# A pre-norm attention and int8 feed-forward kernel: order of the first loads, LayerNorm steps of batch 0, and multiplications of the identity at the start

### What is the reference?

```python
x = x + attn(layernorm(x), wq, bq, wk, bk, wv, bv, wo, bo)   # x: 16 x 512 x 256, float32
x = x + ffn(layernorm(x), rhs)

def layernorm(x, eps=1e-5):
    m, v = mean(x, -1), var(x, -1)
    return (x - m) / sqrt(v + eps)

def attn(x):                       # 16 heads of 16
    q, k, v = heads(x @ wq + bq), heads(x @ wk + bk), heads(x @ wv + bv)
    q, k = rope(q), rope(k)        # rotation by tables cos, sin
    y = softmax(q @ k.T * 16 ** -0.5) @ v
    return merge(y) @ wo + bo

def ffn(x):                        # both sides rounded to int8, scaled by their absolute maxima
    return (int8(x) @ int8(rhs)) * scale_x * scale_rhs
```

### What was edited?

ScalarE issues the four bias columns first and wq, wk, cos and sin behind them. Each of wq and wk has a semaphore of its own. For batch 0, VectorE adds epsilon to the variance, GpSimd takes only the power, and VectorE makes the shift in one instruction (three small GpSimd instructions fall away); the four GpSimd steps stay for the other batches. VectorE permutes wq ahead of the scaling of x and wk behind it, and TensorE waits for each of them by itself. Ahead of the transposes TensorE multiplies the 128x128 bfloat16 identity by itself 72 times, into a PSUM tile that is overwritten later.

```diff
+WARM_UPS = 72
...
 @block.gpsimd
-            scale_and_shift(0, ln1_stats, mv1, ln1, ln1_rstd)
+            pool.wait_ge(first_var, 1)
+            nc.gpsimd.tensor_tensor(ln1[:, 1, :], ln1[:, 0, :], neg_half[:, :], ALU.pow).then_inc(first_rstd, 1)
...
 @block.scalar
-            for n, w in enumerate((wq, wk)):
-                act.dma_start(w_raw[:, n], w.rearrange("(k p) n -> p k n", p=P)).then_inc(weights_loaded, 16)
-            act.dma_start(cos_sb[:, :], cos).then_inc(rope_loaded, 16)
-            act.dma_start(sin_sb[:, :], sin).then_inc(rope_loaded, 16)
             with nc.allow_non_contiguous_dma(reason="biases of 256 numbers, once"):
                 for n, bias in enumerate((bq, bk)):
                     for half in range(2):
                         act.dma_start(bqk[:, half, n:n + 1],
                                       bias.rearrange("(h s d) -> s d h", s=2, d=HALF)[half]).then_inc(rope_loaded, 16)
+            for n, w in enumerate((wq, wk)):
+                act.dma_start(w_raw[:, n], w.rearrange("(k p) n -> p k n", p=P)).then_inc(weights_loaded[n], 16)
+            act.dma_start(cos_sb[:, :], cos).then_inc(rope_loaded, 16)
+            act.dma_start(sin_sb[:, :], sin).then_inc(rope_loaded, 16)
...
 @block.vector
-            dve.wait_ge(weights_loaded, 16 * 2)
-            for n, w in enumerate((wq_sb, wk_sb)):
+            dve.wait_ge(ln1_stats, 1)
+            nc.vector.tensor_scalar(ln1[:, 0, :], mv1[:, :, 1], EPS, 1.0, ALU.add, ALU.mult).then_inc(first_var, 1)
+
+            def permute(n, w):
+                dve.wait_ge(weights_loaded[n], 16)
                 for k in range(KT):
                     for half in range(2):
                         last = nc.vector.tensor_copy(
                             w[:, k, half, :].rearrange("p (d h) -> p d h", h=H),
                             w_raw[:, n, k, :].rearrange("p (h s d) -> p s d h", s=2, d=HALF)[:, half])
-            last.then_inc(wperm_made, 1)
-
-            dve.wait_ge(ln1_rstd, 4)
+                last.then_inc(wperm_made, 1)
+
+            permute(0, wq_sb)
+            dve.wait_ge(first_rstd, 1)
+            nc.vector.scalar_tensor_tensor(out=ln1[:, 3, :], in0=mv1[:, :, 0], scalar=-1.0, in1=ln1[:, 1, :],
+                                           op0=ALU.mult, op1=ALU.mult).then_inc(first_shift, 1)
+            dve.wait_ge(first_shift, 1)
             for n in range(TT):
                 nc.vector.tensor_scalar(xn[:, n, :], xn[:, n, :], ln1[:, 1, n:n + 1], ln1[:, 3, n:n + 1],
                                         ALU.mult, ALU.add).then_inc(first_ln, 1)
+            permute(1, wk_sb)
...
 @block.tensor
             pe.wait_ge(ident_made, 4)
             pe.wait_ge(consts_made, CONSTS)
+
+            for _ in range(WARM_UPS):
+                last = nc.tensor.matmul(shared[:, 0:P], ident16[:, :], ident16[:, :], start=True, stop=True)
             for t in range(TT):
                 pe.wait_ge(first_ln, t + 1)
...
-            pe.wait_ge(wperm_made, 1)
             pe.wait_ge(first_xnT_act, 1)
             for which, w in enumerate((wq_sb, wk_sb)):
+                pe.wait_ge(wperm_made, which + 1)
                 for half in range(2):
```

More of the change, by code:

```diff
@@ L197, in build @@
         ones16 = probs[:, 2, 1, 0:P].bitcast(BF16)
-        weights_loaded = sem("weights_loaded")
+        weights_loaded = [sem(f"weights_loaded{n}") for n in range(2)]
         rhs_loaded = sem("rhs_loaded")
@@ L203, in build @@
         first_x = [sem(f"first_x{n}") for n in range(TT)]
+        first_var = sem("first_var")
+        first_rstd = sem("first_rstd")
+        first_shift = sem("first_shift")
         first_ln = sem("first_ln")
@@ L374, in _, with scale_and_shift, normalise @@
             pool.wait_ge(consts_made, CONSTS)
-            def scale_and_shift(b, stats, mv, ln, steps):
+            def scale_and_shift(b, stats, mv, ln, steps, skipped):
                 wait(pool, stats, b + 1)
                 nc.gpsimd.tensor_scalar(ln[:, 0, :], mv[:, :, 1], EPS, 1.0, ALU.add, ALU.mult).then_inc(steps, 1)
-                wait(pool, steps, 4 * b + 1)
+                wait(pool, steps, 4 * (b - skipped) + 1)
                 nc.gpsimd.tensor_tensor(ln[:, 1, :], ln[:, 0, :], neg_half[:, :], ALU.pow).then_inc(steps, 1)
-                wait(pool, steps, 4 * b + 2)
+                wait(pool, steps, 4 * (b - skipped) + 2)
                 nc.gpsimd.tensor_tensor(ln[:, 2, :], mv[:, :, 0], ln[:, 1, :], ALU.mult).then_inc(steps, 1)
-                wait(pool, steps, 4 * b + 3)
+                wait(pool, steps, 4 * (b - skipped) + 3)
                 nc.gpsimd.tensor_scalar(ln[:, 3, :], ln[:, 2, :], -1.0, 1.0, ALU.mult, ALU.mult).then_inc(steps, 1)
-            def normalise(b, stats, mv, ln, steps, source, target, done):
-                scale_and_shift(b, stats, mv, ln, steps)
-                wait(pool, steps, 4 * b + 4)
+            def normalise(b, stats, mv, ln, steps, source, target, done, skipped):
+                scale_and_shift(b, stats, mv, ln, steps, skipped)
+                wait(pool, steps, 4 * (b - skipped) + 4)
                 for n in range(TT):
@@ L416, in slot @@
                 if b is not None:
-                    normalise(b, ln2_stats, mv2, ln2, ln2_rstd, residual(b), ffn_rows(b), ln2_done)
+                    normalise(b, ln2_stats, mv2, ln2, ln2_rstd, residual(b), ffn_rows(b), ln2_done, 0)
                 b = batch_after_first(s, LN1_APPLY)
                 if b is not None:
-                    normalise(b, ln1_stats, mv1, ln1, ln1_rstd, xn, xn, ln1_done)
+                    normalise(b, ln1_stats, mv1, ln1, ln1_rstd, xn, xn, ln1_done, 1)
                 b = batch_at(s, QUANT_ROUND)
```

### What did one profiled run look like?

How to read it: one execution, slowest core, us unless ns; L and a number is a source line. 1 busy time by engine, 2 the same in 40 slices (tenths; PEclk the granted TensorE clock), 3 DMA queues, 4 the chain that set the end, 5 groups by cost and what they waited for, 6 DMA issues and landing times.

```text
span 1146.3 us, 16323 instructions
## 1 busy us (share of the span) xinstructions
PE 1043.1 (91%) x5562; PEld 438.8 (38%) x5562; DVE 846.7 (74%) x1162; ACT 761.7 (66%) x1465; POOL 612.6 (53%) x663
## 2 busy tenths in 40 slices
PE   5469999999999999999999999999999999999732
PEld 2133434444444444444444444444444444423211
DVE  5597777778778787778778787778778787788232
ACT  1147777777676777777676777777676777777600
POOL 2262444756475765756475765756474765621243
PEclk9589999999999999999999999999999999999965
DMA  4312042432424243433324243433324241420220
GB/s 117 123 56 65 21 132 57 126 80 89 108 60 107 58 124 75 125 82 92 105 62 105 58 124 75 124 80 94 105 60 108 56 125 57 125 63 21 57 65 18
DMA packets 95427, 97.07 MB, mean 85 GB/s; under 512 B 15602, under 2 KB 90994, under 8 KB 95346
## 3 DMA queue, kind: packets, MB, share of 16 engines
q1 hardware_dynamic: 92034, 93.16, 29.7%
q10 hardware_dynamic: 3312, 2.89, 0.8%
HBM read 27.27 MB, written 8.91 MB: 32 GB/s over the span
## 4 chain that ended last, share of the span: by engine, by line
PE 75%; DVE 11%; ACT 5%; issue 4%; DMA 2%; POOL 2%; SPq 1%; POOLq 0%; ACTq 0%; DVEq 0%
PE y_acc L950 19%; PE scoresT L917 17%; PE scores L932 15%; PE shared L901 12%; PE shared L892 8%; DVE rowmax L734 5%; ACT probs L554 3%; DVE f_amax L799 2%; DVE f L717 1%; PE shared L858 1%; PE shared L885 1%; SPq L272 1%; ACT xqT L538 1%; DVE y_recip L787 1%; DMA q_stack<-parts 1%
## 5 line engine op out<-in xcount | busy, mean ns | idle before, releaser
L734 DVE TENSOR_REDUCE rowmax<-scores 128x2 f32<-128x1024 f32 x512 | 618.4, 1218 | 152.2 <-PE scores L932 150.2
L554 ACT ACTIVATE probs<-scoresT 128x512 f32<-128x512 f32 x1024 | 598.1, 601 | 176.7 <-PE scoresT L917 163.1
L917 PE MATMUL scoresT<-q_stack,k_stack 98*128 98x512 bf16 x1024 | 387.7, 383 | 17.5 <-ACT probs L554 13.3
L932 PE MATMUL scores<-k_stack,q_stack 96*128 96x512 bf16 x1024 | 308.9, 383 | 10.6 <-DVE rowmax L734 7.4
L950 PE MATMUL y_acc<-probs,v_ones 128*17 128x512 f32 x2048 | 269.5, 598 | 1.7 <-ACT y_quad L580 1.7
L917 PEld LDWEIGHTS scoresT<-q_stack,k_stack 98*128 98x128 bf16 x1024 | 97.8, 97 | 234.6 <-ACT probs L554 170.0
L932 PEld LDWEIGHTS scores<-k_stack,q_stack 96*128 96x128 bf16 x1024 | 100.6, 99 | 109.0 <-DVE rowmax L734 12.8
L530 ACT ACTIVATE qk<-shared,bqk 128x256 f32<-128x256 f32 x120 | 57.2, 477 | 59.6 <-PE shared L892 59.6
L441 POOL TENSOR_TENSOR f<-x,f 128x1024 f32<-128x1024 f32 x15 | 35.8, 2390 | 112.0 <-DVE f L717 112.0
L414 POOL TENSOR_TENSOR parts<-qk,parts 128x1024 bf16<-128x1024 f32 x30 | 63.9, 2131 | 58.6 <-ACT parts L568 58.6
L454 POOL TENSOR_TENSOR parts<-qk,sin_sb 128x512 f32<-128x512 f32 x30 | 38.5, 1283 | 97.1 <-ACT qk L530 97.1
(11 more groups left out here) (104 smaller groups left out, 915.7 us busy)
## 6 DMA issues: line engine op xcount, KB each, us to landing
q_stack<-parts SPq DMA_DIRECT2D x192, 128.0 KB
k_stack<-parts SPq DMA_DIRECT2D x186, 128.0 KB
xn<-in_L_attn_x_dram SPq DMA_DIRECT2D x16, 512.0 KB, 7.9
y_raw<-y_quad SPq DMA_DIRECT2D x128, 64.0 KB
yT<-recips SPq DMA_DIRECT2D x32, 256.0 KB
x<-in_L_attn_x_dram SPq DMA_DIRECT2D x15, 512.0 KB, 4.1
out_dram<-f SPq DMA_DIRECT2D x15, 512.0 KB, 5.1
q_stack<-maxparts SPq DMA_DIRECT2D x128, 4.0 KB, 1.7
```

The costliest lines, as they stand in the source:

```text
L554: nc.scalar.activation(probs[:, h % 8, kt, :], scoresT[kt % 2][:, :], ACT.Exp, scale=SCALE).then_inc(exp_done, 1)
L734: nc.vector.tensor_reduce(rowmax[:, g % 2, col:col + 2], scores[pair][:, :, :], AX.X, ALU.max).then_inc(rowmax_done, 1)
L917: nc.tensor.matmul(scoresT[kt % 2][:, :], k_stack[:, b % 2, h, kt * P:(kt + 1) * P], q_stack[:, b % 2, h, :], start=True, stop=True).then_ ...
L932: last = nc.tensor.matmul(scores[pair][:, u, :], q_stack[0:ROWS, b % 2, h, qt * P:(qt + 1) * P], k_stack[0:ROWS, b % 2, h, :], start=True, ...
```

### What were the times without the change?

| what | us |
|---|---|
| median of 3 runs (1145.06 to 1147.58) | 1145.11 |
| the profiled execution's own time | 1148.35 |
| its span, first to last instruction | 1146.3 |
| TensorE busy | 1043.1 (91%) |
| VectorE, ScalarE, GpSimd busy | 846.7 (74%), 761.7 (66%), 612.6 (53%) |
| issue of the four tiles of x (SyncE) | 0.72 to 2.54 |
| statistics of the four tiles begin | 3.36, 4.34, 7.33, 8.41 |
| issue of wq, wk, cos, sin (ScalarE) | 0.72 to 2.72 |
| issue of the four bias columns (ScalarE) | 2.76 to 6.29 |
| permutation of wq, wk (VectorE) | 9.24 to 10.71 |
| eight transposes of x (TensorE) | 13.04 to 14.98 |
| first transfer into a stack issued | 26.23 |
| first score matmul of the slots | 47.36 |

### What was predicted before the run?

One line of waits through x's load, statistics, GpSimd steps, scaling, transposes and Q's projection bounds the start. Earlier transposes (1.3 to 3.4 us), Q (3.3) and shorter transposes (0.6) sum to 5.2 to 7.3, likeliest 6.4: 1138.7 us, range 1135.8 to 1141.7.

### Faster or slower?

The kernel needs nearly the same time, 0.31% less.

| | before | after |
|---|---|---|
| median of 20 runs each, us | 1145.74 (1144.17 to 1147.58) | 1142.07 (1140.39 to 1144.91) |
| ratio, 95% interval | | 0.9969 (0.9962 to 0.9976) |
| profiled execution's own time, us | 1148.35 | 1142.76 |
| its span, us | 1146.3 | 1140.8 |

The kernel became 3.67 us faster, by the interval 2.7 to 4.4 us. That is just over 0.3%, and 0.37 us outside the range that was forecast.

What follows compares the result with a forecast made beforehand.

Steps and rivals of the forecast that it cites:

- A start that moves earlier moves the end alike: After the first score matmul at 47.36 us: waits three quarters TensorE work in one order, so the end moves equally.
- The stages between Q's projection and the first score matmul shift along: Between Q's projection and the scores: 24 stack transfers, ending at 47.31 us before, start from Q's parts and move along.
- x's last quarter at 5 to 6 us: Batch 0's load: without the weights beside it, x's last quarter lands at 5 to 6 us instead of 8.32.
- GpSimd's power would take up to 2.1 us in its first use: Batch 0's LayerNorm: the one GpSimd step left may grow from 1.04 to about 2.1 us, a first use costing 1.1.
- The scaling near 8.5 us: VectorE's scaling of x in batch 0 could start near 8.5 us instead of 12.48.
- The multiplications, not x, release the transposes: TensorE before the transposes: 72 multiplications at 0.13 us end at 9.5 to 11.6, releasing transposes 1.3 to 3.4 us earlier.
- Q's projection at full rate, 3.3 us saved: Q's eight matmuls, 6.74 us before, should run at 0.43 us each with TensorE already sped up, saving 3.3 us.
- The transposes 0.6 us shorter: The transposes ahead of Q's projection: about 0.6 us more saved with TensorE sped up.
- The forecast's way to a slower kernel: Multiplications at 0.24 us end near 19.5, transposes 6.5 us late, warm clock returns 3.9: 1147.7 us; slower given 0.03.

### Why was the prediction right in its direction and too large?

The main cause of the measured 3.67 us is an earlier start of batch 0 (its first score matmul came at 42.94 us instead of 47.36), and it is smaller than forecast because wq's permutation, put ahead of x's scaling, made the scaling wait for wq (there at 9.13 us, the power done at 7.79). With wq permuted behind the scaling the kernel took 1139.04 us, 0.994 of before, against 0.9969 for the change: a gain of about 6.9 us over the kernel before (interval 5.4 to 8.5), which is the size that was forecast.

- **A start that moves earlier moves the end alike: held, to within 1.6 us.** The first score matmul came 4.42 us earlier, the span ended 5.5 us earlier. In eight profiled executions of the kernel before, the change and its variants, the rest of the span behind that matmul stayed between 1097.6 and 1099.2 us.
- **The stages between Q's projection and the first score matmul shift along: held.** They took 25.08 us before and 25.14 after, and 24.0 to 25.1 in all eight executions.
- **x's last quarter at 5 to 6 us: held.** Its statistics began at 5.50, instead of 8.41.
- **GpSimd's power would take up to 2.1 us in its first use: missed.** It took 1.03. The step that took 1.27 in the kernel before is not slow in its first use: with the four steps left on GpSimd beside the new loads it took 0.19.
- **The scaling near 8.5 us: missed.** It began at 10.05. The forecast had the permutation of wk behind the scaling, but gave no time to wq's landing ahead of it. wq is issued at 3.93, behind four bias columns, and took 5.20 us to land (3.2 before; no run shows why). With the permutation moved behind the scaling, the scaling began at 7.87.
- **The multiplications, not x, release the transposes: missed, with a number that held by chance.** At 0.08 us each on average, not the 0.13 they were priced at, they ended at 7.97 and not at 9.5 to 11.6; the first transpose, at 10.52, waited for the scaling. It came 2.52 us earlier than before, within the forecast 1.3 to 3.4.
- **Q's projection at full rate, 3.3 us saved: missed; this is the term that failed in the sum.** It took 5.31 us, 1.43 less than in the profile of before, 1.9 short of the forecast. The forecast had no gap between the multiplications and the transposes. Behind the idle 2.55 us and the sparse transposes the clock was lost again: granted 0.50 from about 12.3 to 15.7 us. The three profiled executions with such a gap (2.55 us in the change, 2.45 with the LayerNorm steps back on GpSimd, 2.75 with the old order of the loads) all lost it, and Q took 5.20 to 5.36 us. In the two without a gap, the one with 120 multiplications and the one with wq permuted behind the scaling, it stayed at 1.00 and Q took 3.70 us. Even the 1.43 is not shown to be the multiplications': without any, Q took 4.27 us in the one execution that was profiled.
- **The transposes 0.6 us shorter: held.** From the first transpose to Q's first matmul it is 1.97 instead of 2.49 us, 0.52 less.

The sum with the measured terms, against the profile of before: 2.52 (start of the transposes) + 0.52 + 1.43 = 4.47 us, beside 4.42 at the first score matmul. Against a second profiled execution of before, where the transposes began at 12.18 and Q took 6.29: 1.66 + 0.52 + 0.98 = 3.16, beside 2.96. The measured 3.67 lies between. So the forecast also rested on an execution (1148.35 us) that was 2.6 us slower than the median of its kernel. Nearly a microsecond of the earlier start it priced was that execution's own late x, whose last quarter landed at 8.32 us, against 7.46 in the second.

Of the change's parts, with the loads back in their old order the kernel took 1141.65 us (0.9954), with the LayerNorm steps back on GpSimd 1141.84 (0.9966): neither alone is missed. Without the multiplications it took 1143.26 (0.9977), which puts them at about 0.9 us, not told apart from zero. With 120 of them it took 1141.38 (0.9959), not told apart from the 72 either.

The forecast's way to a slower kernel, multiplications of 0.24 us each that hold the transposes until 19.5 us, did not come: they were over at 7.97.

Of the clock, the Trainium skill says in "TensorE: Matmul & The Clock Gate", Part 1, that how many matmuls run slow at the start differs from run to run of the same kernel. The traces fit this, though of two kernels and not of one: at the same start of 2.26 us the multiplications doubled their rate near 5.5 us in the execution with 72 of them and near 8 us in the one with 120.

### What carries over to other kernels?

When loads are put in a new order, follow each engine's program line by line: a wait for the load that went back, placed ahead of urgent work in the same engine's program, takes the gain (here 2 us). Moving that one piece of work gave about 3 us, more than taking back any one part of the change cost. Work that is to keep TensorE at its full rate has to reach to the real work: ended 2.5 us early, it left half of Q's projection at half rate, and its gain in time was not told apart from none. A gain of a few microseconds in a prologue should be priced from more than one profiled execution: two of the same kernel differed by 1.46 us at the first score matmul.

### What did the runs show of the hardware that was not expected?

The small GpSimd step on 128x4 numbers took 1.27 and 1.26 us in the two executions of before, in the stretches in which VectorE permuted the weights (9.24 to 10.71 and 8.39 to 9.84 us), and ended with the copies both times; with no copies beside it, it took 0.19. So the copies are the likely cause of that 1.1 us; they were not moved alone.

The Trainium skill says in "SBUF — State Buffer", section "SBUF: two separate sides", that VectorE and GpSimd share a pair of ports as an exclusive lock, which a VectorE instruction in a two-port mode takes: the first to start has it for its whole instruction, and the other fully blocks. Whether these copies ran in such a mode no trace shows. The slow step fits a lock, except that it was held until the last of the eight copies ended, and not for one of 0.26 us. GpSimd's power, run beside the copies of wq with the loads in their old order, took 1.09 instead of 1.03 us, so that instruction was hardly held.
